# VectorE reads gamma and beta from PSUM in the last two batches, and GpSimd takes two tiles of the second last

### Which function is being tuned?

```python
x: (16, 512, 512)   ctx_512: (16, 120, 256)
...
    def _L0_xattn_ref(emb, latent, Wq, bq, Wk, bk, Wv, bv, gamma, beta):
        B, T, E = (8, 2048, 512)
        M, L = (128, 256)
        EPS = 1e-06
        q = jnp.einsum('bte,ef->btf', emb, Wq) + bq
        k = jnp.einsum('bml,le->bme', latent, Wk) + bk
        v = jnp.einsum('bml,le->bme', latent, Wv) + bv
        scale = 1.0 / jnp.sqrt(jnp.asarray(E, dtype=q.dtype))
        w = jnp.einsum('bte,bme->btm', q, k) * scale
        w = jax.nn.softmax(w, axis=1)
        pred = jnp.einsum('btm,bme->bte', w, v)
        x = pred + emb
        mu = jnp.mean(x, axis=-1, keepdims=True)
        var = jnp.var(x, axis=-1, keepdims=True)
        return (x - mu) * jax.lax.rsqrt(var + EPS) * gamma + beta
```

### What was edited?

ScalarE copies gamma into one PSUM bank and beta into another in slot 15. VectorE reads them there in slots 16 and 17 instead of the copies in SBUF. The two banks were those of the last products (tiles 2 and 3 of batch 15), which now go to two other banks; the tile 2 product gets a wait for an earlier residual. GpSimd and ScalarE now have two tiles of batch 14, and VectorE two instead of three.

```diff
--- before.py
+++ after.py
@@ -47,7 +47,7 @@
 RING = 4
 LOOP_FROM = 2
 POOL_J = 3
-LAST_POOL_J = (3, 1, 1)
+LAST_POOL_J = (3, 2, 1)
 TAIL = 2
 SQUARE_J = 2
 PROB_SCALE = 2.0 ** 15
@@ -75,7 +75,7 @@
     LC = L // P
     SCALE = float(E) ** -0.5
     assert T == RJ * P and E == EC * P and L == LC * P and M <= P and EC * M + 1 <= 512
-    assert LAST_POOL_J[-TAIL:] == (1, 1) and TAIL == 2 and B % 2 == 0
+    assert LAST_POOL_J[-1] == 1 and TAIL == 2 and B % 2 == 0
     assert LC == 2 and FC == 4 and EC == 4 and B * M == 15 * P and 15 * L <= 2 * RJ * E
 
     with ExitStack() as stack:
@@ -162,7 +162,8 @@
         pv_ps = [bank(f"pv_ps{i}", [P, 512]) for i in range(2)]
 
         y_ps = [bank_[:] for bank_ in (pv_ps[0], pv_ps[1], v_ps, pv_ps[0])]
-        last_y_ps = [*(bank_[:].rearrange("p j q -> p (j q)") for bank_ in xT_ps), s_ps[:], g_ps[:]]
+        last_y_ps = [*(bank_[:].rearrange("p j q -> p (j q)") for bank_ in xT_ps), v_ps[:], pv_ps[1][:]]
+        gamma_ps, beta_ps = g_ps, s_ps
         ctxT_v = ctx_ps[:, 0:LC * M].rearrange("p (c m) -> p c m", m=M)
         g_v = g_ps[:, 0:EC * M].rearrange("p (c m) -> p c m", m=M)
         w_ps = v_ps[0:M, 0:L]
@@ -241,6 +242,7 @@
         dve_out = sem("dve_out")
         tail_out = [[sem(f"tail_out{b}_{j}") for j in range(RJ)] for b in range(TAIL)]
         tail_stored = sem("tail_stored")
+        norm_in_psum = sem("norm_in_psum")
 
         def slots(eng, slot, loop_from=LOOP_FROM, end=B + 2):
 
@@ -429,6 +431,8 @@
                     pe.wait_ge(v_copied, b + 3)
                 if j == 3 and is_in(b, 0, B - 1):
                     pe.wait_ge(y_done, RJ * b + 1)
+                if j == 2 and is_slot(b, B - 1):
+                    pe.wait_ge(y_done, RJ * (B - 2) + 3)
                 for n, (of_p, of_v) in enumerate(PASSES):
                     if j == 0 and n == len(PASSES) - 1:
                         pe.wait_ge(prob_low, b + 1)
@@ -501,7 +505,7 @@
 
                     scores(s, k)
                 if is_slot(s, B):
-                    keep_warm(12, g_ps)
+                    keep_warm(12, last_y_ps[0])
                 if last:
                     pe.wait_ge(v_low, s)
                     pe.wait_ge(prob_high, s)
@@ -627,6 +631,9 @@
                     exponential(s - 1)
                     if is_slot(s, 1):
                         ctx_to_high(2, 2)
+                    if is_slot(s, B - 1):
+                        act.wait_ge(g_copied, EC * B)
+                        act.activation(gamma_ps[:], gamma_all[:], ACT.Copy).then_inc(norm_in_psum, 1)
                     probs_to_high(s - 1)
                 if is_slot(s, 1):
                     v_to_high(0, 0)
@@ -635,6 +642,9 @@
                     copy_xT(s, 3)
                 if is_in(s, 2, B) or is_slot(s, B + 1):
                     normalise()
+                if is_slot(s, B - 1):
+                    act.wait_ge(prob_low, s)
+                    act.activation(beta_ps[:], beta_all[:], ACT.Copy).then_inc(norm_in_psum, 1)
                 if main and not is_slot(s, B - 1):
                     copy_xT(s, 2)
                     copy_xT(s, 3)
@@ -822,7 +832,10 @@
                     else:
                         dve.wait_ge(sums_negated, negated(s - 1, RJ - 1))
                     dve.wait_ge(obuf_free[k % 2], obuf_fills(k, r))
-                    dve.scalar_tensor_tensor(obuf[:, k % 2, j, :], xbuf[:, kn, j, :], by, gamma_all[:], op, ALU.mult)\
+                    if is_slot(s, B):
+                        dve.wait_ge(norm_in_psum, 2)
+                    dve.scalar_tensor_tensor(obuf[:, k % 2, j, :], xbuf[:, kn, j, :], by,
+                                             (gamma_all if is_in(s, 2, B) else gamma_ps)[:], op, ALU.mult)\
                         .then_inc(dve_gamma, 1)
 
                 def rescale(j):
@@ -830,7 +843,8 @@
                     dve.wait_ge(rstd_done, s - 1)
                     dve.wait_ge(dve_gamma, (RJ - POOL_J) * (s - 2) + moved(s) + j - groups[0] + 1)
                     done = dve.scalar_tensor_tensor(obuf[:, k % 2, j, :], obuf[:, k % 2, j, :],
-                                                    rstd[:, k % 2, j:j + 1], beta_all[:], ALU.mult, ALU.add)
+                                                    rstd[:, k % 2, j:j + 1],
+                                                    (beta_all if is_in(s, 2, B) else beta_ps)[:], ALU.mult, ALU.add)
                     if is_slot(s, B) or is_slot(s, B + 1):
                         done.then_inc(tail_out[s - B][j], 1)
                     elif j == RJ - 1:
@@ -968,7 +982,7 @@
                     for j in range(share):
                         pool.wait_ge(pool_gamma, POOL_J * (s - 2) - moved(s) + j + 1)
                         done = pool.tensor_tensor(obuf[:, k % 2, j, :], obuf[:, k % 2, j, :], beta_all[:], ALU.add)
-                        done.then_inc(pool_out if is_in(s, 2, B) else tail_out[s - B][0], 1)
+                        done.then_inc(pool_out if is_in(s, 2, B) else tail_out[s - B][j], 1)
 
                 if is_in(s, 2, B + 2):
                     times_gamma()
```

### Where does the old version spend its time?

The page is one execution under the profiler, slowest core; times in us unless marked ns, Lnnn a source line. Parts: engine busy times, 40 slices in busy tenths (PEclk is TensorE's granted clock), DMA queues, the critical chain, the costliest instruction groups (busy, mean ns, idle before and its releaser), DMA issues.

```text
span 225.4 us, 4210 instructions
## 1 busy us (share of the span) xinstructions
PE 195.5 (87%) x1162; PEld 118.2 (52%) x1162; DVE 188.4 (84%) x453; ACT 161.0 (71%) x342; POOL 173.5 (77%) x192
## 2 busy tenths in 40 slices
PE   5999799999999999998999999898999898999000
PEld 3656567475656564656474747374646564534000
DVE  0693884898989898979898989998989899869993
ACT  2381757688796969695969697868788878877610
POOL 1000004089999999999999999999999999999792
PEclk9999999999999999999999999999999999999755
DMA  6999314005555555463636363636373544040454
GB/s 221 411 369 378 131 54 177 4 0 186 204 193 207 190 193 204 163 233 140 218 153 211 160 206 145 233 144 212 148 231 163 198 176 186 0 189 1 186 206 166
DMA packets 9600, 40.52 MB, mean 180 GB/s; under 512 B 1010, under 2 KB 2930, under 8 KB 5748
## 3 DMA queue, kind: packets, MB, share of 16 engines
q1 hardware_dynamic: 9584, 40.37, 48.8%
q10 hardware_dynamic: 4, 0.00, 0.0%
HBM read 23.60 MB, written 16.78 MB: 179 GB/s over the span
## 4 chain that ended last, share of the span: by engine, by line
POOL 57%; issue 16%; PE 10%; DVE 5%; ACT 4%; DMA 3%; DVEq 1%; POOLq 1%; ACTq 0%
POOL obuf L963 20%; POOL obuf L970 18%; POOL rstd L996 6%; POOL v_part L956 6%; POOL square_mean L982 3%; DMA out<-obuf 2%; PE pv_ps L357 2%; POOL var_eps L986 2%; PE g_ps L381 2%; PE s_ps L381 2%; POOL var_eps L989 1%; DVE obuf L832 1%; DVEq L81 1%; DMA bias_rows<-in_L_xattn_bk 1%; PE v_ps L402 1%
## 5 line engine op out<-in xcount | busy, mean ns | idle before, releaser
L963 POOL TENSOR_TENSOR obuf<-obuf,gamma_all 128x512 f32<-128x512 f32 x44 | 61.0, 1410 | 1.6 <-ACT obuf L623 1.6
L970 POOL TENSOR_TENSOR obuf<-obuf,beta_all 128x512 f32<-128x512 f32 x44 | 58.0, 1345 | 0.1
L443 PE MATMUL s_ps<-xT,gT 128*120 128x512 f32 x120 | 54.0, 592 | 0.0
L435 PE MATMUL pv_ps<-v_part,prob_part 120*128 120x512 f16 x135 | 36.1, 381 | 7.6 <-DVE xbuf L843 3.0
L623 ACT ACTIVATE obuf<-xbuf,shift,rstd 128x512 f32<-128x512 f32 x44 | 32.8, 805 | 11.3 <-POOL shift L1001 11.3
L560 ACT ACTIVATE xT<-xT_ps 128x512 f32<-128x512 f32 x64 | 34.3, 588 | 5.0 <-PE xT_ps L421 5.0
L421 PEld LDWEIGHTS xT_ps<-ident,xbuf 128*128 128x128 f32 x256 | 29.7, 141 | 10.3 <-issue 7.5
L443 PEld LDWEIGHTS s_ps<-xT,gT 128*120 128x120 f32 x120 | 21.9, 183 | 24.3 <-issue 16.0
L421 PE MATMUL xT_ps<-ident,xbuf 128*128 128x128 f32 x256 | 33.3, 273 | 0.3 <-ACT xT L560 0.3
L843 DVE SCALAR_TENSOR_TENSOR xbuf<-pv_ps,back_y,xbuf 128x512 f32<-128x512 f32 x45 | 32.4, 741 | 0.1
L956 POOL TENSOR_TENSOR v_part<-v_scaled,v_part 120x512 f16<-120x512 f32 x16 | 19.5, 1221 | 11.9 <-ACT v_part L593 11.5
(11 more groups left out here) (124 smaller groups left out, 278.3 us busy)
## 6 DMA issues: line engine op xcount, KB each, us to landing
xbuf<-in_x SPq DMA_DIRECT2D x16, 1024.0 KB, 4.8
out<-obuf SPq DMA_DIRECT2D x14, 1024.0 KB, 4.2
out<-obuf SPq DMA_DIRECT2D x8, 256.0 KB, 2.5
obuf<-in_ctx SPq DMA_DIRECT2D x3, 640.0 KB, 7.5
ctx_nat<-in_ctx SPq DMA_DIRECT2D x16, 120.0 KB, 4.2
wq_nat<-in_L_xattn_Wq SPq DMA_DIRECT2D x2, 512.0 KB, 4.9
wk_nat<-in_L_xattn_Wk SPq DMA_DIRECT2D x1, 512.0 KB, 3.7
wv<-in_L_xattn_Wv SPq DMA_DIRECT2D x1, 512.0 KB, 11.7
```

The lines of the kernel that those rows point to most:

```text
L435: mm = pe.matmul(banks[j], prob_part[:, of_p, j * P:(j + 1) * P], v_part[:, k % 2, of_v, :], start=(n == 0), stop=(n == len(PASSES) - 1))
L443: mm = pe.matmul(s_bank(s)[0:M, :], gT[:, k % 2, e, :], xT[:, e, :], start=(e == 0), stop=(e == EC - 1))
L963: pool.tensor_tensor(obuf[:, k % 2, j, :], obuf[:, k % 2, j, :], gamma_all[:], ALU.mult)\
L970: done = pool.tensor_tensor(obuf[:, k % 2, j, :], obuf[:, k % 2, j, :], beta_all[:], ALU.add)
```

### How long did it take before?

| what | us |
|---|---|
| time, median of 3 runs (lowest to highest) | 227.28 (226.93 to 227.44) |
| profiled execution, its own time | 227.21 |
| its span | 225.4 |
| busy: PE, DVE, ACT, POOL | 195.5, 188.4, 161.0, 173.5 |
| chain that ended last: share of POOL, of "issue", of PE, of DVE | 57%, 16%, 10%, 5% |
| GpSimd's small chain in slot 15: first start, end of shift | 208.56, 210.52 |
| the same chain in slot 16: first start, end of shift | 212.88, 216.17 |
| last store that waits for a free output buffer (batch 13): transfer | 208.63 to 212.48 |
| beta add of GpSimd, three in a row beside VectorE's residuals (L970 at 204.86) | 3.74 for three |
| last gamma multiply and last beta add of GpSimd, start | 217.87, 219.65 |
| store of one tile (256 KB), issue to landing, median of the last 8 | 2.5 |

### Did it help?

Change in run time: -0.73%.

| | before | changed |
|---|---|---|
| time, median (lowest to highest) | 227.11 (226.93 to 227.44), 4 runs | 225.39 (225.37 to 225.76), 4 runs |
| the same pair measured again | 227.26 (226.77 to 228.11), 13 runs | 225.67 (225.47 to 225.93), 4 runs |
| profiled execution: its time, its span | 227.21, 225.4 | 225.76, 224.0 |
| end of VectorE's last, of GpSimd's last instruction | 221.78, 221.24 | 217.68, 220.86 |
| from the last of these to the end of the span | 3.62 | 3.14 |

The ratio of the first comparison is 0.9927, with a 95% interval of 0.991 to 0.9944; that of the second is 0.9934 (0.9917 to 0.995). The kernel is faster by 1.6 to 1.7 us, and the prediction had said 1.1.

A forecast was written before the change was run, and what follows sets the result against it. The prediction took the last batch's normalisation, with VectorE and GpSimd holding each other up, to set the end. Taking 0.8 us (earlier last store) and 0.3 (lone transfer) off 227.28 gave 226.2 us, range 225.7 to 226.9 in 8 of 10.

The forecast's parts named there:

- main cause: Last batch's normalisation: VectorE and GpSimd hold each other up; PSUM gamma and beta give VectorE steps of 0.74 us, GpSimd's 1.25.
- the times along GpSimd: From slot 16: start 211.44, two gamma multiplies to about 213.95, small instructions, then four steps of 5.0 us to about 221.0.
- small chain: GpSimd's small instructions after its gamma multiplies in slot 16, up to shift: 1.96 us, as in slot 15, instead of 3.29.
- ScalarE's copies were to cost nothing: About 0.7 us each: the second fits 0.78 us idle ahead of the exponential, the first a wait for the softmax scale.
- both terms of the sum: At the kernel's end: 0.8 us from issuing the last store earlier, perhaps 0.3 from its transfer going alone.
- the reading of the second tile: GpSimd's second tile in slot 16 is paid for by the faster chain: shift at about 215.9 against 216.17.
- The way to the other side: PSUM does not free the engines: GpSimd ends near 224.5, about 230 us; slower by over 0.2% had chance 0.06.

### Why was the prediction right about the direction and too small?

The prediction was 226.2 us (225.7 to 226.9), and 225.39 us was measured, outside its range. The main cause of the gain is that VectorE no longer reads two SBUF tensors per step beside GpSimd; the step that failed is the size of the gain at the end of the kernel.

**Right, the main cause.** It said that VectorE and GpSimd hold each other up in the last two slots, and that gamma and beta in PSUM, as an operand of VectorE's steps, end this. The last three rescales of VectorE went from 5.08 to 2.06 us and GpSimd's large steps from 1.47 to 1.77 us down to 1.25. The number that shows it: the same kernel with ScalarE's copies in SBUF instead of PSUM took 228.58 us, the changed kernel 225.39 and 225.67 in two comparisons. The Trainium skill, page "SBUF — State Buffer", section "Who interferes with whom", states that a VectorE instruction with two SBUF inputs contends with a GpSimd instruction that reads SBUF, and one with at most one SBUF input, outside VectorE's two-port modes, does not. The traces agree: beside GpSimd's large steps a rescale takes 1.7 us with beta in SBUF, be it the shared tensor or a copy of VectorE's own, and 0.74 us with beta in PSUM.

**Right, the times along GpSimd.** Its end was put at about 221.0 and came at 220.86; its small chain was put at 1.96 us and took 1.92; VectorE's rescales were to end near 218.0 and ended at 217.68 (three in a row take 2.06 us, a little under 3 x 0.74). ScalarE's copies were to cost nothing: both lie in gaps, and the exponential behind the second still waits 0.29 us for VectorE.

**Wrong, the size of both terms of the sum.** The prediction took off 0.8 us because the last store is issued earlier, and "perhaps 0.3 from the transfer" because it goes alone. In the profiles the last instruction ends 0.92 us earlier (221.78 to 220.86), and the stretch behind it shrinks by 0.48 us (3.62 to 3.14). With one ready store moved behind the last instruction again that stretch is 3.70 us, so the second store costs 0.56 us there. Together the terms are 1.40 us, not 1.1.

**What took the time out of the range.** With 1.40 us the sum would have come to 225.9 us, inside the range. The other 0.5 us is in no term of it. The median of the kernel before, 227.28 us in the prediction, is 227.11 with a fourth run, which is 0.17 us of it. The rest, 0.3 us, is what the medians differ by (1.72 us) beyond the profiles; 0.08 us of it is a lag that the changed kernel's profile has already at 195 us. Measured again the medians differ by 1.59. Profiled executions of nearly the same kernels lie up to 0.6 us apart after their first 32 us, ahead of all changed work, so the range left little room for such differences. What makes executions differ there is open.

**Wrong, the reading of the second tile.** That the second tile given to GpSimd "is paid for by the faster chain" of small instructions held only against the kernel before: the chain's last result was there at 215.86 instead of 216.17, as forecast. The PSUM operands make the chain fast with or without the tile. With the copies alone, VectorE keeping three tiles, the kernel took 223.32 us, a gain of 4.0 us on the kernel before (ratio 0.982, 0.9794 to 0.9847), of which 3.7 us lie in the last 30 us of the profiles, where the changed work is. The tile then lays one gamma multiply and one beta add, 2.5 us, on GpSimd, which sets the end, and takes them from VectorE, which then waits 0.90 us for rstd. So the change is two things: the PSUM operands, which bring 4.0 us, and the tile, which gives 2.1 to 2.35 of them back. The tile alone, with all in SBUF, made the kernel 1.3 us slower (228.60 us). The measured 1.6 to 1.7 us is about what is left; in the last 30 us of the profiles it is 3.7 less 2.2, or 1.5 us.

**The way to the other side** (the two engines still in each other's way, GpSimd's end near 224.5, about 230 us) did not come. Its 230 us was also too long for its own case: in the kernel with the second tile and both operands in SBUF, GpSimd ended at 223.75 and the time was 228.6 us.

### What carries over to other kernels?

Where VectorE and GpSimd work side by side and VectorE's step reads two SBUF tensors, look whether one of them can lie in a free PSUM bank: two copies of ScalarE of 0.6 us each, in its gaps, saved 4.0 us here, 3.7 us of it in the part of the kernel that they touch. When a contention goes away, share out the work anew from the uncontended lengths, and cost each part of a change against the kernel with the other part already in, not against the kernel before. At the very end, count how many stores are issued behind the last instruction: one more cost 0.56 us in one pair of profiles. Before taking the difference of two spans for the gain, compare the start of an instruction ahead of the change in both: here the executions were up to 0.6 us apart before it.

### What did the runs show of the hardware?

The contention stretches GpSimd's tiny instructions too. On 128 x 4 elements square_mean takes 0.65 us and var_eps 0.58 us beside VectorE steps with two SBUF operands, and 0.20 us without; the power that gives rstd went from 1.01 to 1.33 us. In the last three slots of these runs it is stretched only where such a VectorE step is under way when it starts. In the kernel before it takes 1.33 us in slot 16, and in slot 15, where it starts at 209.18 and the first such step only at 209.71, it takes 1.02:

```profile
209.18 1.02 POOL L996 TENSOR_TENSOR rstd<-var_eps,minus_half 128x4 f32<-128x4 f32 x1
...
214.33 1.33 POOL L996 TENSOR_TENSOR rstd<-var_eps,minus_half 128x4 f32<-128x4 f32 x1
```

With the second tile on GpSimd, VectorE itself waits for this chain: of the 1.45 us that gamma in SBUF costs there, 0.8 us is the chain.

The two engines are not slowed by the full length of the other's instruction. Where large steps alternate, a pair takes 1.67 to 1.74 us. Back to back and undisturbed a rescale takes 0.66 us (one starts every 0.66 us where three take 2.06) and a GpSimd step about 1.24 (2.49 for two), 1.9 us in all. The same page of the Trainium skill, "SBUF — State Buffer", section "SBUF: two separate sides", calls the port pair that the two engines share an exclusive lock: whichever starts first has it for the whole instruction. Most of the other's length is indeed added to each, but the measured pair is 0.2 us shorter than the sum.
